# Sorted edges of three words, read between the first and the second convolution, and a third tile buffer for the later three

## The chip, the cores and the metric

The kernel runs on one core of a Trainium2 chip, as one program. The metric is the device time of one execution in microseconds. Of three executions of the kernel before, the median was 10872.27 us (10849.06 to 10873.46). A separate execution was recorded by the profiler; all rows below come from it.

## The reference

A graph of 6250 nodes and 106250 directed edges (50000 random pairs in both directions, and a loop at each node) goes through four residual blocks, each behind a layer norm and a relu:

```
x += attention(h, src, dst)                 # softmax over the edges into a node, 4 heads of 8
x += five graph convolutions (h @ W, sum over edges of h[src] * dis[src] * w * dis[dst], norm over all nodes, relu)
x += dHdx @ J.T - dHdx @ D.T                # gradient of a small edge network, forward and backward over all edges
x += relu([h, mean of h over incoming edges] @ W + b)
```

Features are 32 wide between the blocks and 64 wide inside the convolutions. All is float32.

## The kernel before

Nodes are padded to 6400 (128 partitions of 50), edges to 106496 (128 partitions of J = 832). Sums over edges are made in two ways. Where the value on an edge is a product of node values, the kernel builds a dense matrix of nodes by nodes in DRAM and multiplies it: `cells_w` holds the weights, `cells_c` the number of edges between two nodes, `cells_t` the same, transposed. Each is filled by 832 indirect puts on POOL, each of 128 single words, one per partition. Where the value is made on the edge itself, rows are fetched by index, scanned and put back, again 832 indirect DMAs on POOL for a pass.

A convolution (`dense_pe`, L615) multiplies 50 tiles of `cells_w`, each 128 x 6400 words (3200 KB), by the layer's rows, and adds a 51st tile, `HOT`, for runs of edges that cross a partition. SP loads the tiles (`tiles_sp`, L603) into the arena's buffers `TILE[0..2]` in the order of the table `DENSE` (L371), whose second column is the number of buffers of a stage: three for gcn1, gcn2 and mean, two for gcn3, gcn4, gcn5, hsum and dh1. A load waits until PE has done the tile that was in its buffer. Ahead of the 51st tile PE waits for two small copies on DVE (`beyond_dve`, L640). DVE then takes the sums out of PSUM, norms them over all nodes, and PE makes the next layer's rows.

The counts need equal edges side by side, so edges are sorted by source: DVE, PE and ACT work out each edge's place (`rank_dve`), and POOL puts each edge's record to its place in the DRAM tensor `sorted` (`sort_pool`, L952), 832 puts. A record has four words: source, target, weight and the edge's number. ACT reads the sorted records back into `E4` (`cells_act`, L1140), and DVE makes from them the addresses and values of `cells_c` and `cells_t` (`cells_dve`, L1066), with two short trips through DRAM for runs that cross partitions. `E4` starts at word 12800 of the arena, which is `TILE[2]`; its records are read until `cells_turned`.

The order on each engine is the order of the code. On DVE `cells_dve` stands between gcn2 and gcn3, on ACT `cells_act` stands behind gcn2's norm. POOL's order: puts of `cells_w`, sort, puts of `cells_c`, puts of `cells_t`, fetches of a2 (with 50 puts of ka's rows behind the sixth group of 16), puts of `xd`. SP loads the tiles of gcn1 to gcn5, waits until all puts of `cells_c` have landed, and loads the halves of `cells_c` for the second block's attention ("attend"). SP's table of ka (`t_ka`) is written when ka is made, and POOL puts ka's rows only then.

Of the kernel before, what the change touches and what calls it, by code (L numbers as in the profile page):

```python
# [24 lines left out]
DUMP = NR  # L25
HALF, QUARTER = NR // 2, NR // 4
LATE = 2.0 ** 20
GROUP = 4
# [47 lines left out]
def build(nc, x_in, src_in, dst_in, src_t_in, w_in, weights_in, vectors_in, out):  # L76
    ctx = ExitStack()
    with ctx:
# [8 lines left out]
        S = Semaphores()  # L87
# [4 lines left out]
        def dram(name, shape, dt=F32):  # L92
            return nc.dram_tensor(name, shape, dt).ap()
# [31 lines left out]
        sums = sb("sums", [P, 256])  # L125
# [37 lines left out]
        def region(at, n):  # L163
            assert at + n <= SIZE
            return arena[:, at:at + n]
# [44 lines left out]
        XQ, XK = dram("xq", (ER, 32)), dram("xk", (ER, 128))  # L210
        A2E, DE, XD = dram("a2_edges", (EP, 64)), dram("d_edges", (EP, 64)), dram("xd", (EP, 64))
        TB = {n: dram("t_" + n, (NR, f)) for n, f in (("kv", 64), ("q", 32), ("a2", 64), ("ka", 128))}
        SORTED = dram("sorted", (EP + 2, 4))
        ROW = {n: dram("row_" + n, (1, NR)) for n in ("dis", "count_d", "count_s", "a_src", "a_dst", "start")}
        SPILL = dram("spill", (P, 6500))
        KEEP = {n: dram("keep_" + n, (P, HALF)) for n in ("k0", "k1")}
# [20 lines left out]
        hot_hi = [region(18440 + b * 104, 102).bitcast(BF16) for b in range(2)]  # L237
        counted = region(18648, NT)
        starts = region(18700, NT)
        SDWE = region(39836, 4 * J)  # L240
        pos_q = region(43164, J + GROUP).bitcast(I32)

        LONG = 1024
# [25 lines left out]
        ZERO = region(37092, 2048)  # L269
        ENDS41, ATTN, TMP2, HN2, DEN = (region(a, n) for a, n in ((4096, 2050), (6146, 1664), (7810, 1664), (9474, 1664), (11138, 200)))  # L270

        E4 = region(12800, 4 * (J + 2))
        EQS, EQD, SUM_C = region(16136, J + 1), region(16970, J + 1), region(17804, J)
        INTS = region(16136, J).bitcast(I32)
        cell_d, cell_s = (region(32100 + k * J, J).bitcast(I32) for k in range(2))
        val_c = region(33764, J)
        INT2 = region(34596, J).bitcast(I32)
# [88 lines left out]
        for name, n in STEPS:  # L366
# [1 line left out]
            total += n  # L368


        DENSE = [("gcn1", 3, NT + 1), ("gcn2", 3, NT + 1), ("gcn3", 2, NT + 1), ("gcn4", 2, NT + 1), ("gcn5", 2, NT + 1),  # L371
                 ("hsum", 2, NT), ("dh1", 2, NT), ("mean", 3, NT)]
        TAKES, taken = {}, [0] * TILES
        for name, n, tiles in DENSE:
# [61 lines left out]
        def put(pool, table, index, source):  # L436
            return pool.indirect_dma_start(table, bass.IndirectOffsetOnAxis(ap=index, axis=0), source, None)  # L437
# [516 lines left out]
        def sort_pool(pool):  # L954
            for c in range(J):
                if c % GROUP == 0:
                    pool.wait_ge(S["places_made"], c // GROUP + 3)
                put(pool, SORTED, pos_q[:, GROUP + c:GROUP + c + 1], SDWE[:, 4 * c:4 * c + 4]).then_inc(S["sorted"], 16)


        def network():
# [104 lines left out]
        def cells_dve(dve):  # L1066
            dve.wait_ge(S["zeroed"], 16 * 2 * NT)
            dve.wait_ge(S["xk_filled"], 16 * 52)
            dve.wait_ge(S["sorted_read"], 16 * 5)
            dve.memset(ONES_J, 1.0)  # L1070
            dve.memset(LAST_J, 0.0)
            dve.tensor_scalar(INT2, E_I2, PITCH - 1, None, ALU.bitwise_and)
            e4 = E4.rearrange("p (j k) -> p j k", k=4)
            now, before = slice(1, J + 2), slice(0, J + 1)
            here = slice(1, J + 1)
            dve.tensor_tensor(EQS, e4[:, now, 0], e4[:, before, 0], ALU.is_equal)
            dve.tensor_tensor(EQD, e4[:, now, 1], e4[:, before, 1], ALU.is_equal)
            dve.tensor_copy(edge_keys[:, 0:1], e4[:, 1, 0:1])
            dve.tensor_copy(edge_keys[:, 1:2], e4[:, J, 0:1])
            dve.tensor_copy(OS.ends[:, 0:1], e4[:, 0, 0:1])  # L1080
            dve.tensor_copy(OS.ends[:, 1:2], e4[:, J + 1, 0:1])
            dve.drain()
            dve.tensor_copy(OS.same[:], EQS[:, 0:J])
            dve.tensor_tensor(EQD, EQD, EQS, ALU.mult)
            dve.tensor_copy(DUMP_D, INT2)
            dve.drain()
            dve.tensor_tensor_scan(SUM_C, EQD[:, 0:J], ONES_J, 0.0, ALU.mult, ALU.add)
            dve.tensor_tensor_scan(LEAD, EQD[:, 0:J], LAST_J, 1.0, ALU.mult, ALU.add)
            dve.tensor_scalar(INTS, E_I2, 13, None, ALU.arith_shift_right)
            dve.drain()  # L1090
            for k, a in enumerate((SUM_C[:, J - 1:J], LEAD[:, J - 1:J], EQD[:, 0:1])):
                dve.tensor_copy(sums[:, k:k + 1], a)
            ready(dve, "run_ends")

            dve.tensor_scalar(LAST_J, EQD[:, 1:J + 1], -1.0, 1.0, ALU.mult, ALU.add)
            dve.tensor_scalar(DUMP_S, INTS, float(DUMP), None, ALU.add)
            dve.drain()
            dve.tensor_tensor(PICK, e4[:, here, 0], DUMP_S, ALU.subtract)
            dve.tensor_tensor(PICK2, e4[:, here, 1], DUMP_D, ALU.subtract)
            dve.drain()  # L1100
            dve.tensor_tensor(PICK, PICK, LAST_J, ALU.mult)
            dve.tensor_tensor(PICK2, PICK2, LAST_J, ALU.mult)
            dve.drain()

            part_of = lambda k, a, b: CARRIES[0:1, k * P + a:k * P + b]
            dve.wait_ge(S["carry_moved"], 16 * 2)
            dve.memset(CARRIES[0:1, 3 * P:5 * P], 0.0)
            dve.drain()
            for k in range(2):
                dve.tensor_tensor(part_of(3 + k, 1, P), part_of(2, 1, P), part_of(k, 0, P - 1), ALU.mult)  # L1110
            dve.drain()
            dve.tensor_tensor_scan(part_of(5, 0, P), part_of(4, 0, P), part_of(3, 0, P), 0.0, ALU.mult, ALU.add)
            ready(dve, "carries_made")
            dve.tensor_tensor(INTS, PICK, DUMP_S, ALU.add)
            dve.tensor_tensor(INT2, PICK2, DUMP_D, ALU.add)
            dve.drain()
            dve.tensor_scalar(cell_d, INTS, 13, None, ALU.logical_shift_left)
# [12 lines left out]
            dve.tensor_tensor(INTS, PICK, DUMP_S, ALU.add)  # L1130
            dve.tensor_tensor(INT2, PICK2, DUMP_D, ALU.add)
            dve.drain()
            dve.tensor_scalar(cell_s, INTS, 13, None, ALU.logical_shift_left)
            dve.tensor_copy(dst_s, e4[:, here, 1])
            dve.tensor_copy(at_d, e4[:, here, 3])
            dve.drain()
            dve.tensor_tensor(cell_s, cell_s, INT2, ALU.bitwise_or)
            ready(dve, "cells_turned")

        def cells_act(act):  # L1140

            act.wait_ge(S["sorted"], 16 * J)
            e4 = E4.rearrange("p (j k) -> p j k", k=4)
# [128 lines left out]
        def _(dve):  # L1272
# [46 lines left out]
            edges = SDWE.rearrange("p (c k) -> p c k", k=4)  # L1319
            for i in range(13):  # L1320
                at = slice(64 * i, 64 * i + 64)
                dve.wait_ge(S["edges_turned"], 2 * i + 1)
                dve.tensor_copy(lo_q[:, at], bank[i % 2][:, 0:64])
                dve.tensor_copy(hi_q[:, at], bank[i % 2][:, 64:P]).then_inc(S["edges_taken"], 1)
                dve.wait_ge(S["edges_turned"], 2 * i + 2)
                dve.tensor_copy(edges[:, at, 1], bank[2 + i % 2][:, 0:64])
                dve.tensor_copy(edges[:, at, 2], bank[2 + i % 2][:, 64:P]).then_inc(S["edges_taken"], 1)
            dve.drain()
            dve.scalar_tensor_tensor(src_q, hi_q, float(P), lo_q, ALU.mult, ALU.add)
            dve.drain()  # L1330
            dve.tensor_copy(edges[:, :, 0], src_q)
            dve.tensor_copy(edges[:, :, 3], SDW_I)

            dve.wait_ge(S["cols_turned"], 1)
            dve.tensor_copy(vec_cols[:, 0:29], bank[4][:, 0:29])
# [151 lines left out]

            dve.wait_ge(S["dis_read"], 16 * 6)
            for layer, f in GCN.items():
                if layer == 3:  # L1490
                    cells_dve(dve)
                beyond_dve(dve, layer, f)
                await_dense(dve, f"gcn{layer}")
# [281 lines left out]
        def _(act):  # L1775
# [20 lines left out]
            rank_act(act)  # L1796
            for layer in range(1, 6):
                norm_act(act, layer, FM if layer < 5 else FM[:, 0:QUARTER], relu=layer < 5)
                if layer == 2:
                    cells_act(act)  # L1800
            deviation_act(act, 3)
            weigh_act(act, "attend", a_src)
# [332 lines left out]
        def _(sp):  # L2135
# [20 lines left out]
                sp.dma_start(R[f][EP:EP + P, :], ZERO[:, 0:f]).then_inc(S["filled"], 16)  # L2156
                sp.dma_start(R[f][EP + P:EP + P + 1, :], ZERO[0:1, 0:f]).then_inc(S["filled"], 16)
            for r in (0, EP + 1):
                sp.dma_start(SORTED[r:r + 1, :], side[0][0:1, 0:4]).then_inc(S["filled"], 16)
# [160 lines left out]
```

## Time and profile before

| what | value |
|---|---|
| median of three executions | 10872.27 us |
| profiled execution | 10879.9 us |
| its span | 10878.1 us |
| POOL busy | 6484.7 us (60%), 6251 instructions |
| PE busy | 5112.5 us (47%) |
| DVE busy | 4613.1 us (42%) |
| ACT busy | 2850.8 us (26%) |
| DMA, mean over the span | 247 GB/s |

Times are in microseconds from the span's start. An engine's busy time leaves out waits and the issue of DMAs by SP and ACT; an indirect DMA on POOL counts as busy while POOL writes its descriptors, and lands later. "idle before <-releaser" names what ended the idle time ahead of an instruction; "issue" means that nothing shown in the profile did.

### The profile page before, as it was taken

The page shows a single profiled execution, that of the slowest core. Times are in us where ns is not written, and L with a number is a line of the kernel's source. Part 1 is how long each engine was busy: PE and PEld are TensorE (multiplying, and loading weights), DVE is VectorE, ACT ScalarE, POOL GpSimd, SP SyncE. Part 2 cuts the span into 40 slices and gives each one's busy share as a digit, 9 for nine tenths or more (in the row PEclk, how much of TensorE's full clock was granted, in tenths as well). Part 3 has the DMA queues.
Part 4 walks back from the last instruction along what each step waited for, and adds up shares of the span by engine and source line. Part 5 has one row for each costly group of instructions (what it writes and reads, how often), then busy time and mean ns, then how long its engine had stood idle before and what let it go on. Part 6 is the DMA issues. An engine that isn't in the chain of part 4 may idle for free. (4 is left out here: it accounts for less than half of the span.)

```text
span 10878.1 us, 89264 instructions
## 1 busy us (share of the span) xinstructions
PE 5112.5 (47%) x33607; PEld 2495.0 (23%) x33607; DVE 4613.1 (42%) x6087; ACT 2850.8 (26%) x2186; POOL 6484.7 (60%) x6251
## 2 busy tenths in 40 slices
PE   1000069972577767553676542433203330177755
PEld 0000058860122222211122112333201000122222
DVE  5677767750000010004997005877501003299930
ACT  0111100000000000004997003555300005299920
POOL 4777677776565757777888777877776770100000
PEclk5555555556798888766999766666656665589977
DMA  5665479999998988883555963544415773265568
GB/s 193 223 215 207 146 193 351 349 349 382 425 392 366 360 315 355 345 342 115 194 182 171 388 239 139 194 171 175 150 46 197 289 283 141 80 205 180 190 279 357
DMA packets 747820, 2685.47 MB, mean 247 GB/s; under 512 B 195960, under 2 KB 405995, under 8 KB 664792
## 3 DMA queue, kind: packets, MB, share of 16 engines
q1 hardware_dynamic: 517666, 2380.87, 57.2%
q0 software_dynamic: 213744, 171.80, 6.3%
q10 hardware_dynamic: 16070, 128.24, 2.9%
q8 instruction: 216, 3.54, 0.1%
q14 instruction: 124, 1.02, 0.0%
HBM read 1913.69 MB, written 766.75 MB: 246 GB/s over the span
## 5 line engine op out<-in xcount | busy, mean ns | idle before, releaser
L626 PE MATMUL ps<-arena 128*32 128x400 f32 (+2 forms) x12200 | 2133.4, 707 | 1759.4 <-DMA arena<-cells_w 900.9
L789 PE MATMUL ps<-arena 128*33 128x400 f32 x6400 | 1220.9, 529 | 678.1 <-DVE arena L780 676.7
L626 PEld LDWEIGHTS ps<-arena 128*32 128x32 f32 (+1 forms) x12200 | 644.0, 153 | 3243.7 <-issue 1470.9
L437 POOL DMA_INDIRECT cells_t<-arena x832 | 1083.5, 1302 | 297.3 <-issue 297.3
L434 POOL DMA_INDIRECT arena<-t_a,arena x832 | 947.1, 1138 | 253.4 <-issue 253.4
L437 POOL DMA_INDIRECT sorted<-arena x832 | 811.7, 976 | 475.4 <-issue 475.4
L437 POOL DMA_INDIRECT cells_c<-arena x832 | 822.1, 988 | 384.9 <-issue 312.2
L437 POOL DMA_INDIRECT cells_w<-arena x832 | 812.3, 976 | 302.7 <-issue 302.7
L437 POOL DMA_INDIRECT xd<-arena x832 | 823.7, 990 | 260.9 <-issue 253.4
L434 POOL DMA_INDIRECT arena<-t_kv,idx x832 | 816.3, 981 | 257.9 <-issue 253.2
L774 DVE TENSOR_TENSOR arena<-arena 128x1600 f32<-128x1600 f32 x400 | 728.1, 1820 | 215.8 <-DMA arena<-cells_c 131.8
L644 DVE COPY carry<-ps 64x128 f32<-64x128 f32 (+1 forms) x5 | 1.5, 295 | 1863.6 <-PE ps L626 1863.5
L780 DVE SCALAR_TENSOR_TENSOR arena<-arena 128x1600 f32<-128x1600 f32 x400 | 730.2, 1825 | 33.3 <-issue 2.2
L789 PEld LDWEIGHTS ps<-arena 128*33 128x33 f32 x6400 | 363.1, 116 | 1533.6 <-issue 795.9
L763 ACT ACTIVATE arena<-arena,half 128x1600 f32<-128x1600 f32 x400 | 651.6, 1629 | 27.9 <-issue 0.3
L1215 ACT ACTIVATE norm_cols<-norm_cols 128x1 f32<-128x1 f32 x5 | 1.0, 203 | 2474.3 <-DVE norm_cols L1197 2474.3
L558 DVE TENSOR_TENSOR_SCAN arena<-ps,arena 128x512 f32<-128x512 f32 (+2 forms) x494 | 591.4, 1263 | 7.7
L844 PE MATMUL ps<-arena 128*128 128x50 bf16 x832 | 72.3, 219 | 1052.6 <-DVE arena L832 1052.6
L765 ACT ACTIVATE arena<-arena 128x1600 f32<-128x1600 f32 x300 | 456.1, 1520 | 0.0
L941 PE MATMUL ps<-arena,packT 128*128 128x50 f32 x1664 | 434.9, 412 | 0.0
L941 PEld LDWEIGHTS ps<-arena,packT 128*128 128x128 f32 x1664 | 434.7, 336 | 0.0
L553 DVE SCALAR_TENSOR_TENSOR arena<-carry,m,arena 128x1 f32<-128x1 f32 (+1 forms) x52 | 14.3, 276 | 978.7 <-ACT arena L540 976.4
(515 smaller groups left out, 8021.6 us busy)
## 6 DMA issues: line engine op xcount, KB each, us to landing
arena<-cells_w SPq DMA_DIRECT2D x250, 3200.0 KB
arena<-cells_c SPq DMA_DIRECT2D x100, 3200.0 KB
cells_w<-arena SPq DMA_DIRECT2D x50, 3200.0 KB, 20.5
cells_c<-arena SPq DMA_DIRECT2D x50, 3200.0 KB
cells_t<-arena SPq DMA_DIRECT2D x50, 3200.0 KB
arena<-cells_c SPq DMA_DIRECT2D x100, 1600.0 KB, 6.7
arena<-cells_t SPq DMA_DIRECT2D x50, 3200.0 KB
arena<-cells_t SPq DMA_DIRECT2D x100, 1600.0 KB, 6.6
```

The lines of the kernel that those rows point to most:

```text
L434: return pool.indirect_dma_start(dst, None, table, bass.IndirectOffsetOnAxis(ap=index, axis=0))
L437: return pool.indirect_dma_start(table, bass.IndirectOffsetOnAxis(ap=index, axis=0), source, None)
L553: dve.scalar_tensor_tensor(first, kept[:, at:at + f], m0[:] if goes_on is None else goes_on, first, ALU.mult, ALU.add)
L558: dve.tensor_tensor_scan(to[:, piece], mask[:, 0:n * CJ], buf[:, piece], 0.0, ALU.mult, ALU.add)
L626: mm = pe.matmul(bank[base + k][g * f:(g + 1) * f, 0:m], rows_of, tile[:, g * width + at:g * width + at + m], start=first, stop=last, skip ...
L763: last = act.activation(EXPO[b], TANH[b], ACT.Exp, scale=0.5, bias=half[:])
L765: last = act.activation(TANH[b], TANH[b], ACT.Square)
L774: last = dve.tensor_tensor(groups_of(EXPO[b]), groups_of(EXPO[b]), piece_of(PART[p], h), ALU.mult)
L780: dve.scalar_tensor_tensor(TANH[b], TANH[b], -1.0, EXPO[b], ALU.add, ALU.mult).then_inc(S["weighed"], 1)
L789: last = pe.matmul(bank[4 * kind + 2 * h + c][64 * g:64 * g + 33, 0:400], own[:, t, :], moving[:, at:at + 400], start=t == 0, stop=t == NT ...
L844: last = pe.matmul(COUNTING, hot_lo[k % 2][:, i * P:(i + 1) * P], hot_hi[k % 2][:, i * (NT + 1):i * (NT + 1) + NT], start=False, stop=True ...
L941: pe.matmul(to[:, 0:NT], packT[k % 2][:, i * P:(i + 1) * P], snap[k % 2][:, i * NT:(i + 1) * NT], start=True, stop=True, skip_group_check= ...
```

## The change

The sorted record loses the weight, which nothing read there, and has three words. Its SBUF copies move: `SDE` takes the place of `SDWE`, and `E3` (2502 words from 22400, inside `FM`, the normed features) that of `E4` in `TILE[2]`; the scratch tensors of `cells_dve` move with it, some now in place of `cells_d` and `val_c`. As `FM` is free only between the second layer's products and its norm, `cells_dve` stands ahead of gcn2's end on DVE and `cells_act` behind gcn1's norm on ACT, with one more wait there. `DENSE` gives gcn3, gcn4 and gcn5 three buffers. The comparison with the record behind a partition's last one becomes an operation of its own (`apart`).

```diff
-        SORTED = dram("sorted", (EP + 2, 4))
+        SORTED = dram("sorted", (EP + 2, 3))
-        SDWE = region(39836, 4 * J)
+        SDE = region(40668, 3 * J)
-        E4 = region(12800, 4 * (J + 2))
-        EQS, EQD, SUM_C = region(16136, J + 1), region(16970, J + 1), region(17804, J)
-        INTS = region(16136, J).bitcast(I32)
+        E3 = region(22400, 3 * (J + 2))
+        EQS, EQD, SUM_C = region(32932, J), region(35428, J), region(33764, J)
-        DENSE = [("gcn1", 3, NT + 1), ("gcn2", 3, NT + 1), ("gcn3", 2, NT + 1), ("gcn4", 2, NT + 1), ("gcn5", 2, NT + 1),
+        DENSE = [("gcn1", 3, NT + 1), ("gcn2", 3, NT + 1), ("gcn3", 3, NT + 1), ("gcn4", 3, NT + 1), ("gcn5", 3, NT + 1),
-                put(pool, SORTED, pos_q[:, GROUP + c:GROUP + c + 1], SDWE[:, 4 * c:4 * c + 4]).then_inc(S["sorted"], 16)
+                put(pool, SORTED, pos_q[:, GROUP + c:GROUP + c + 1], SDE[:, 3 * c:3 * c + 3]).then_inc(S["sorted"], 16)
+            apart = sums[:, 8:10]
-            dve.tensor_tensor(EQS, e4[:, now, 0], e4[:, before, 0], ALU.is_equal)
-            dve.tensor_tensor(EQD, e4[:, now, 1], e4[:, before, 1], ALU.is_equal)
+            dve.tensor_tensor(EQS, e4[:, here, 0], e4[:, before, 0], ALU.is_equal)
+            dve.tensor_tensor(EQD, e4[:, here, 1], e4[:, before, 1], ALU.is_equal)
+            dve.tensor_tensor(apart, e4[:, J, 0:2], e4[:, J + 1, 0:2], ALU.not_equal)
-            dve.tensor_scalar(LAST_J, EQD[:, 1:J + 1], -1.0, 1.0, ALU.mult, ALU.add)
+            dve.tensor_scalar(LAST_J[:, 0:J - 1], EQD[:, 1:J], -1.0, 1.0, ALU.mult, ALU.add)
+            dve.tensor_tensor(LAST_J[:, J - 1:J], apart[:, 0:1], apart[:, 1:2], ALU.max)
...
             act.wait_ge(S["sorted"], 16 * J)
-            e4 = E4.rearrange("p (j k) -> p j k", k=4)
+            act.wait_ge(S["fm_made"], STEP["nm2"] + 7)
+            e4 = E3.rearrange("p (j k) -> p j k", k=3)
...
-                dve.tensor_copy(edges[:, at, 1], bank[2 + i % 2][:, 0:64])
-                dve.tensor_copy(edges[:, at, 2], bank[2 + i % 2][:, 64:P]).then_inc(S["edges_taken"], 1)
+                dve.tensor_copy(edges[:, at, 1], bank[2 + i % 2][:, 0:64]).then_inc(S["edges_taken"], 1)
...
             for layer, f in GCN.items():
-                if layer == 3:
+                if layer == 2:
                     cells_dve(dve)
...
                 norm_act(act, layer, FM if layer < 5 else FM[:, 0:QUARTER], relu=layer < 5)
-                if layer == 2:
+                if layer == 1:
                     cells_act(act)
```

On DVE, between the end of gcn1 and the end of gcn2, in the kernel before: the copies of L1513 make gcn2's rows, L644 and L646 are the two copies for the 51st tile of gcn2, and L1173 starts its norm.

```order
L1513 TENSOR_TENSOR arena<-ps,dis 128x512 [waits fm_made] x6
L1513 TENSOR_TENSOR arena<-ps,dis 128x128 [waits fm_made]
L644 COPY carry<-ps 64x128 [waits tile_done1]
L646 COPY spread_carry<-ps 128x64 [waits beyond_turned]
L1173 SCALAR_TENSOR_TENSOR arena,norm_cols<-ps,arena 128x458 [waits tile_done2]
```

The same place in the changed kernel, where the lines are L1514 for the rows, L643 and L645 for the two copies and L1070 to L1138 for `cells_dve`.

```order
L1514 TENSOR_TENSOR arena<-ps,dis 128x512 [waits fm_made] x6
L1514 TENSOR_TENSOR arena<-ps,dis 128x128 [waits fm_made]
L1070 MEMSET arena 128x832 [waits sorted_read,xk_filled,zeroed]
L1071 MEMSET arena 128x832
...
L1138 TENSOR_TENSOR arena<-arena 128x832
L643 COPY carry<-ps 64x128 [waits tile_done1]
L645 COPY spread_carry<-ps 128x64 [waits beyond_turned]
L1175 SCALAR_TENSOR_TENSOR arena,norm_cols<-ps,arena 128x458 [waits tile_done2]
```

All 42 rows of `cells_dve`, the first of which waits for the sorted edges, now stand ahead of the two copies of gcn2 that they stood behind; before, they stood ahead of those of gcn3.

On ACT, around the reads of the sorted edges in the kernel before: L1215 and L1217 are a layer's norm, first gcn2's, then gcn3's.

```order
L1217 ACTIVATE arena<-arena,norm_cols 128x3200 [waits norm_made]
L1215 ACTIVATE norm_cols<-norm_cols 128x1 [waits graph_var]
L1217 ACTIVATE arena<-arena,norm_cols 128x3200 [waits norm_made]
L1145 DMA arena<-sorted 128x3328 [waits sorted]
L1146 DMA arena<-sorted 128x4
L1147 DMA arena<-sorted 127x4
```

The same in the changed kernel, where L1217 and L1219 are the norm: first gcn1's, then, behind nine DMAs, gcn2's.

```order
L1219 ACTIVATE arena<-arena,norm_cols 128x3200 [waits norm_made]
L1147 DMA arena<-sorted 128x2496 [waits fm_made,sorted]
L1148 DMA arena<-sorted 128x3
L1149 DMA arena<-sorted 127x3
L1150 DMA arena<-sorted 1x3
L1151 DMA ends_s<-sorted 127x1
L1154 DMA carry_rows<-sums 128x3x1 [waits made]
```

The reads stand one norm earlier, have three words a record, and wait for gcn2's rows besides the sort.

## Rows read from the trace of the kernel before

**Rows 1.** The page: POOL by slices of the span, and the chain that ended last.

```profile
POOL 4777677776565757777888777877776770100000
...
POOL 18%; ACT 7%; issue 6%; DMA 4%; ACTq 3%; PE 2%; DVE 1%; DVEq 1%; POOLq 0%; SPq 0%
```

**Rows 2.** Timeline of POOL, 2600 to 5000: start, us, instruction [idle before it].

```profile
2735.58 0.97 POOL L437 DMA_INDIRECT sorted<-arena  x1 [44.33 <-issue]
...
2937.28 0.97 POOL L437 DMA_INDIRECT sorted<-arena  x1 [58.18 <-issue]
...
3109.29 0.97 POOL L437 DMA_INDIRECT sorted<-arena  x1 [25.54 <-issue]
...
3311.43 0.97 POOL L437 DMA_INDIRECT sorted<-arena  x1 [58.54 <-issue]
...
3469.55 0.97 POOL L437 DMA_INDIRECT sorted<-arena  x1 [11.43 <-issue]
...
3623.61 0.97 POOL L437 DMA_INDIRECT sorted<-arena  x1 [10.47 <-issue]
...
3775.92 0.97 POOL L437 DMA_INDIRECT sorted<-arena  x1 [8.76 <-issue]
...
3900.49 2.30 POOL L437 DMA_INDIRECT cells_c<-arena  x1 [72.69 <-DVEq L202]
...
4982.92 0.97 POOL L437 DMA_INDIRECT cells_c<-arena  x1 [3.01 <-issue]
```

**Rows 3.** Timeline of DVE: ends of the convolutions, `cells_dve`, start of the attention.

```profile
2994.55 0.30 DVE L644 COPY carry<-ps 32x128 f32<-32x128 f32 x1 [603.82 <-PE ps L626]
...
3409.54 0.29 DVE L644 COPY carry<-ps 64x128 f32<-64x128 f32 x1 [379.11 <-PE ps L626]
...
3858.16 0.75 DVE L1070 MEMSET arena<- 128x832 f32 x1 [413.94 <-DMA ends_s<-sorted]
...
3911.20 0.29 DVE L644 COPY carry<-ps 64x128 f32<-64x128 f32 x1
...
4405.89 0.29 DVE L644 COPY carry<-ps 64x128 f32<-64x128 f32 x1 [458.03 <-PE ps L626]
...
4861.84 0.30 DVE L644 COPY carry<-ps 32x128 f32<-32x128 f32 x1 [422.55 <-PE ps L626]
...
5043.08 1.83 DVE L774 TENSOR_TENSOR arena<-arena 128x1600 f32<-128x1600 f32 x1 [131.78 <-DMA arena<-cells_c]
```

**Rows 4.** Timeline of ACT: the first scores of the attention.

```profile
4920.36 1.63 ACT L761 ACTIVATE arena<-arena,a_src 128x1600 f32<-128x1600 f32 x1 [19.22 <-DMA arena<-row_a_dst]
```

**Rows 5.** Timeline of POOL: the first put of ka's rows.

```profile
6541.70 1.01 POOL L437 DMA_INDIRECT xk<-arena,start_s  x1 [0.30 <-issue]
```

**Rows 6.** Timeline of SP's queue: ka goes to DRAM.

```profile
6452.18 0.32 SPq L2237 DMA_DIRECT2D t_ka<-arena  x1
```

**Rows 7.** Timeline of ACT's queue: the longest issue among the reads of the sorted edges.

```profile
3835.43 20.23 ACTq L1148 DMA_DIRECT2D arena<-sorted  x1
```

**Rows 8.** Waits, 2585 to 5040: engine, line, what for; us in total, times, longest.

```profile
DVE arena L1107 <- DMA arena<-carry_rows: 9.4, 1, 9.4
...
DVE arena L1121 <- DMA sums<-carry_rows: 7.6, 1, 7.6
```

**Rows 9.** Busy time by stretch: ..., PEclk, DMA share, GB/s; across gcn1's end.

```profile
3000.00:3050.00 50.00, 38.05 (x358) 22.08 (x352) 15.84 (x41) 3.26 (x2) 38.73 (x38) 0.86 0.60 242
```

**Rows 10.** DMA queues, 2800 to 3000 (q0 is POOL's, q1 SP's): packets, MB, share.

```profile
q1 hardware_dynamic: 3712, 84.51, 99.2%
q0 software_dynamic: 3537, 0.23, 1.3%
```

**Rows 11.** The same, 4120 to 4320.

```profile
q1 hardware_dynamic: 3136, 71.68, 88.2%
q0 software_dynamic: 4640, 0.08, 1.7%
```

More of the change, by code:

```diff
@@ L1072, in cells_dve @@
             dve.tensor_scalar(INT2, E_I2, PITCH - 1, None, ALU.bitwise_and)
-            e4 = E4.rearrange("p (j k) -> p j k", k=4)
-            now, before = slice(1, J + 2), slice(0, J + 1)
-            here = slice(1, J + 1)
-            dve.tensor_tensor(EQS, e4[:, now, 0], e4[:, before, 0], ALU.is_equal)
-            dve.tensor_tensor(EQD, e4[:, now, 1], e4[:, before, 1], ALU.is_equal)
+            e4 = E3.rearrange("p (j k) -> p j k", k=3)
+            here, before = slice(1, J + 1), slice(0, J)
+            dve.tensor_tensor(EQS, e4[:, here, 0], e4[:, before, 0], ALU.is_equal)
+            dve.tensor_tensor(EQD, e4[:, here, 1], e4[:, before, 1], ALU.is_equal)
+            dve.tensor_tensor(apart, e4[:, J, 0:2], e4[:, J + 1, 0:2], ALU.not_equal)
             dve.tensor_copy(edge_keys[:, 0:1], e4[:, 1, 0:1])
@@ L1082, in cells_dve @@
             dve.drain()
-            dve.tensor_copy(OS.same[:], EQS[:, 0:J])
+            dve.tensor_copy(OS.same[:], EQS)
             dve.tensor_tensor(EQD, EQD, EQS, ALU.mult)
@@ L1086, in cells_dve @@
             dve.drain()
-            dve.tensor_tensor_scan(SUM_C, EQD[:, 0:J], ONES_J, 0.0, ALU.mult, ALU.add)
-            dve.tensor_tensor_scan(LEAD, EQD[:, 0:J], LAST_J, 1.0, ALU.mult, ALU.add)
-            dve.tensor_scalar(INTS, E_I2, 13, None, ALU.arith_shift_right)
+            dve.tensor_tensor_scan(SUM_C, EQD, ONES_J, 0.0, ALU.mult, ALU.add)
+            dve.tensor_tensor_scan(LEAD, EQD, LAST_J, 1.0, ALU.mult, ALU.add)
+            dve.tensor_scalar(cell_d, E_I2, 13, None, ALU.arith_shift_right)
             dve.drain()
@@ L1093, in cells_dve @@
             ready(dve, "run_ends")
-            dve.tensor_scalar(LAST_J, EQD[:, 1:J + 1], -1.0, 1.0, ALU.mult, ALU.add)
-            dve.tensor_scalar(DUMP_S, INTS, float(DUMP), None, ALU.add)
+            dve.tensor_scalar(LAST_J[:, 0:J - 1], EQD[:, 1:J], -1.0, 1.0, ALU.mult, ALU.add)
+            dve.tensor_tensor(LAST_J[:, J - 1:J], apart[:, 0:1], apart[:, 1:2], ALU.max)
+            dve.tensor_scalar(DUMP_S, cell_d, float(DUMP), None, ALU.add)
             dve.drain()
@@ L1113, in cells_dve @@
             ready(dve, "carries_made")
-            dve.tensor_tensor(INTS, PICK, DUMP_S, ALU.add)
+            dve.tensor_tensor(cell_d, PICK, DUMP_S, ALU.add)
             dve.tensor_tensor(INT2, PICK2, DUMP_D, ALU.add)
             dve.drain()
-            dve.tensor_scalar(cell_d, INTS, 13, None, ALU.logical_shift_left)
+            dve.tensor_scalar(cell_d, cell_d, 13, None, ALU.logical_shift_left)
             dve.drain()
@@ L1129, in cells_dve @@
             dve.drain()
-            dve.tensor_tensor(INTS, PICK, DUMP_S, ALU.add)
+            dve.tensor_tensor(cell_s, PICK, DUMP_S, ALU.add)
             dve.tensor_tensor(INT2, PICK2, DUMP_D, ALU.add)
             dve.drain()
-            dve.tensor_scalar(cell_s, INTS, 13, None, ALU.logical_shift_left)
+            dve.tensor_scalar(cell_s, cell_s, 13, None, ALU.logical_shift_left)
             dve.tensor_copy(dst_s, e4[:, here, 1])
-            dve.tensor_copy(at_d, e4[:, here, 3])
+            dve.tensor_copy(at_d, e4[:, here, 2])
             dve.drain()
@@ L1142, in cells_act @@
             act.wait_ge(S["sorted"], 16 * J)
-            e4 = E4.rearrange("p (j k) -> p j k", k=4)
+            act.wait_ge(S["fm_made"], STEP["nm2"] + 7)
+            e4 = E3.rearrange("p (j k) -> p j k", k=3)
             part_rows = lambda a: SORTED[a:a + (EP if a < J else EP - J), :].rearrange("(p j) k -> p j k", j=J)
@@ L1318, in _ @@
             ready(dve, "digits_made")
-            edges = SDWE.rearrange("p (c k) -> p c k", k=4)
+            edges = SDE.rearrange("p (c k) -> p c k", k=3)
             for i in range(13):
@@ L1331, in _ @@
             dve.tensor_copy(edges[:, :, 0], src_q)
-            dve.tensor_copy(edges[:, :, 3], SDW_I)
+            dve.tensor_copy(edges[:, :, 2], SDW_I)
             dve.wait_ge(S["cols_turned"], 1)
@@ L2158, in _ @@
             for r in (0, EP + 1):
-                sp.dma_start(SORTED[r:r + 1, :], side[0][0:1, 0:4]).then_inc(S["filled"], 16)
+                sp.dma_start(SORTED[r:r + 1, :], side[0][0:1, 0:3]).then_inc(S["filled"], 16)
             upto_sp(sp, OD)
```

## The prediction

> **What bounds the kernel now.** I read the page first: the chain that ended last names POOL's indirect DMAs before anything else, and POOL is the one engine that is busy five tenths or more in every slice from the second to the 33rd of 40 [rows 1]. POOL works through runs of 832 puts or fetches: the cells of the weights, the sort, cells_c, cells_t, the fetches of a2, then xd. So I took the timeline of POOL next [rows 2]. In the stretch of the sort and of cells_c it waits for another engine once, 72.69 us for DVE, between the last sorted put (3900.49 - 72.69 = 3827.80) and the first cells_c put. All other idle time stands ahead of every 113th put of a run, and its length follows the tile loads that run beside it: 44 to 58 us beside gcn1 and gcn2 (three buffers), 25.54 where a pause between layers fell into it, 8.8 to 11.4 beside gcn3 (two buffers), 3.01 with no loads. A run of 832 is seven such blocks and 41 puts; the last 41 of the sort took 3827.80 - 3775.92 = 51.9 us, 1.27 us each, and 113 without a stop are 144 us.
>
> Then DVE [rows 3]. L644 opens the end of each convolution: 2994.55, 3409.54, 3911.20, 4405.89, 4861.84, so 415.0 us for gcn2 and 494.7 and 456.0 for gcn4 and gcn5. Ahead of gcn3's end DVE stood 413.94 us until the sorted edges were read, while PE ran gcn3; its period, 501.7, is only 7 us over gcn4's, so that wait cost little where it stood. The attention stage starts at 5043.08, after 131.78 us for cells_c, not for x1: ACT had its first scores at 4920.36 [rows 4]. So the convolutions have slack against POOL there. Later they have more: POOL needs ka at its first xk put, 6541.70, and ka was made by 6452.18, 89.5 us sooner [rows 5, 6].
>
> **Part 1: the sort's end.** gcn2's tiles are all loaded near 3402 and two tiles of gcn3 follow; then the third buffer waits for gcn2's last product, and that for DVE. At that point 71 puts of the block begun at 3311.43 are out, so 42 + 113 + 113 + 41 = 309 remain, at least 393 us. DVE would reach gcn2's end at 3409.54 and stands in `cells_dve` instead. DMA is idle meanwhile, so three stops (11.43, 10.47, 8.76) shrink to 3.01 each: 21.6 us, sort done at 3806 (from 3797, all stops gone, to 3828, none shorter).
>
> **Part 2: from sort to cells.** The 72.7 us hold one read that blocked ACT's queue for 20.23 us [rows 7] and 9.4 + 7.6 us in which DVE waited for the carries to travel through DRAM [rows 8]; these were loaded queues. Idle, I take 18 and 15 us off, estimates just under the rows: 40 us, cells_c starts at 3846. Bounds: 0 to 37 us off, 3833 to 3901 with part 1. The three-word edges change no count of puts, and blocks of 16-byte and of 4-byte puts last the same beside two buffers (3623.61 - 3469.55 = 154 us; cells_c 4982.92 - 3900.49 = 1082.4 us in seven, 155 each), so 12 bytes are taken at nothing. Thirteen copies fewer at the start are worth some 2 us; one tiny compare and one maximum more on DVE are under 0.5 us.
>
> **Part 3: the convolutions.** DVE frees itself 3911.20 - 3900.49 = 10.7 us after cells_c starts: gcn2's L644 moves from 3409.54 to 3857, 447 us later. ACT's norm of gcn2 and PE's last tile queue behind it, and SP's loads behind PE. From there three layers follow at gcn2's 415.0: gcn5's L644 at 5102 against 4861.84. ACT's first scores came 58.5 us behind that, so 5160, and DVE could start the attention at about 5166. The third buffer does give back 79.7 + 41 us on gcn4 and gcn5, and 87 on gcn3 (501.7 to 415), 208 in all; the wait takes 447.
>
> **Part 4: cells_c beside three buffers.** Before, these puts ran beside gcn4 and gcn5 with two buffers and then beside nothing. Now they run beside three layers with three. Full blocks there: 2937.28 - 2735.58 = 201.7 and 3311.43 - 3109.29 = 202.1; the one with a pause between layers 172.0. In such a pause the DMA share fell to 0.60 [rows 9]. The traffic tells why: between 2800 and 3000 POOL's queue moved 3537 packets beside 3712 of the tiles, one for one [rows 10], beside two buffers 4640 against 3136 [rows 11]. At 113 puts in 154 us the latter is 31.6 packets a put; 3537 packets are then 112 puts in 200 us, 1.79 each, and 113 take 202. POOL issues faster than that, and stops until its queue is served.
> The Trainium skill, "DMA: Bandwidth & Descriptors", section "Queues, rings and completion order", says that a DMA engine takes turns between the queues that have work, a whole packet at a time. By that rule alone, with 22.8 KB a tile packet, 424 GB/s over 16 engines and two put packets per engine and put, a block is an estimated 194 us, and the shift below would be about 40 us smaller; the trace agrees with the turns and has 202 for the block, which I use.
> From 3846: the first block has some 50 us without saturating loads (gcn3's first product starts about 36 us after L644), so like a pause and a little more, 180, to 4026; 202 to 4228; gcn3 ends inside the next, 172, to 4400; 202 to 4602; 172 to 4774; 202 to 4976; in the seventh the loads end near 5090, 148, to 5124; 41 puts more, to 5176. Before it ended at 5034.8 (seven blocks, 4982.92, and 41 x 1.27). Shift 141, rounded with some slow puts beside norms to 143. The attention would start at 5043.08 + 143 = 5186, 20 us behind what x1 allows.
>
> **Sum.** -21.6 (sort) - 33 (read and carries) + 197 (cells_c lasts 1330 instead of 1134) = +143. Behind the attention's start nothing changes: cells_t starts with it as before, and POOL, a2 and ka all move by the same. -2 at the start gives +141. The profiled execution took 10879.9 us (span 10878.1); the median shown is 7.6 us lower, and the shift is added to it: 10872 + 141 = 11013.
>
> **Rivals.**
> *B: cells_c keeps the two-buffer pace.* Then it ends at 3846 + 1082 + 52 = 4980 and x1 decides: attention at 5166, 123 us later. POOL, with cells_t begun early, is ready ahead of time, and waits at the xk puts for ka: 123 - 89.5 = +34, so 10904. For it: stops are rows of one run, the sort's, and cells_c was never seen beside three buffers. Against: both runs had the same stops beside two, and the packets alternate one for one.
> *C, faster: three buffers make the layers quicker than gcn2 was.* Its place is the three periods behind 3857, its price three us a us, if B's pace holds too. ka then allows 3857 + 3p + 64 - 5043 - 89.5 = 3p - 1211, so from p = 403.7 down the kernel gains; at 395, -26 us, 10844. For it: the layers start with three tiles resident. Against: gcn2 did so too, and its queue filled 99.2% of the DMA time beside it [rows 10].
> *D, later still: nothing is won back from the idle DMA and the pauses give no relief.* cells_c starts at 3900 (+54), and two blocks last 202 instead of 172 (+60): +255, 11127. For it: the 72.7 us were measured once. Against: one block with a pause was 172.
> That the change doesn't do what it says, as the sort could be over when gcn2 ends, is excluded by the 309 puts left.
>
> **How the numbers follow.** Forecast 0.82, B 0.09, C 0.05, D 0.04. 0.3% is 33 us, about what a measurement of this kernel can tell from no change. The forecast and D are slower, C faster, B stands on the edge, half slower and half the same: faster 0.05, same 0.04, slower 0.91. The forecast's own range: cells_c's start 13 us sooner to 54 later, one block more or less with relief (30 us), 194 instead of 202 (40), which gives 10940 to 11085 with the ends joined in part; B, C and D lie outside, 0.18 in all.
>
> **What would show it.** In the changed profile: DVE standing in `cells_dve` from about 3030 to 3815, with gcn2's L644 near 3857 and gcn3, gcn4, gcn5 some 415 apart behind it; PE and SP's queue idle from 3420; the sort over near 3806 with stops near 3; about 40 us between sort and cells_c; stops of 25 to 58 us ahead of each 113th cells_c put; the attention waiting for cells_c, by little. Wrong would be: stops near 10 in cells_c (B), periods under 404 (C), an attention that waits for x1, or anything behind 5200 that isn't merely moved.

## The result: 1.5% slower, and the profile after

The changed kernel takes 11038.76 us (median of eight executions, 11031.14 to 11046.88) against 10872.87 (eight, 10849.06 to 10882.89): ratio 1.0154, 95% interval 1.0143 to 1.0165, or 166 us more. The forecast was 11013, in a range of 10940 to 11085. The profiled execution took 11035.69 us; its span is 11033.9 against 10878.1, 155.8 more; executions of one kernel differ by up to 34 us. Three rows of slices from the page of the changed kernel, one slice 276 us, and the engines' shares of the chain that ended last:

```profile
PE   1000069953572077754677551433302330167655
...
PEclk5555555556796599976989775666656665589977
DMA  5566489999994099996555883545414773255568
...
POOL 17%; ACT 7%; issue 6%; DMA 4%; ACTq 3%; PE 2%; DVE 1%; DVEq 1%; POOLq 0%; SPq 0%
```

In the 14th slice, 3586 to 3862 us, PE does almost nothing, TensorE's granted clock stands at 0.5 (the 1.2 GHz level), and the DMA engines carry almost nothing: gcn2 stands still until the sort is over and read. In the four slices behind it the DMA engines are full: gcn3 to gcn5, with three buffers. The chain names POOL first of all, as before [rows 1]. DVE's timeline gives the same in times (start, us, instruction, idle before it; L643 is the kernel before's L644):

```profile
2990.74 0.30 DVE L643 COPY carry<-ps 32x128 f32<-32x128 f32 x1 [601.67 <-PE ps L625]
...
3813.65 0.75 DVE L1070 MEMSET arena<- 128x832 f32 x1 [789.21 <-DMA ends_s<-sorted]
...
3852.50 0.29 DVE L643 COPY carry<-ps 64x128 f32<-64x128 f32 x1
...
4267.13 0.29 DVE L643 COPY carry<-ps 64x128 f32<-64x128 f32 x1 [378.95 <-PE ps L625]
...
4680.80 0.29 DVE L643 COPY carry<-ps 64x128 f32<-64x128 f32 x1 [379.04 <-PE ps L625]
...
5094.73 0.30 DVE L643 COPY carry<-ps 32x128 f32<-32x128 f32 x1 [377.86 <-PE ps L625]
...
5204.77 1.82 DVE L773 TENSOR_TENSOR arena<-arena 128x1600 f32<-128x1600 f32 x1 [61.92 <-DMA arena<-cells_c]
```

Against [rows 3]: DVE waits 789 us for the sorted edges instead of 414, gcn2 ends at 3852.50 instead of 3409.54, and three layers 414.6, 413.7 and 413.9 apart follow, where gcn3 to gcn5 took 501.7, 494.7 and 456.0. PE's side of the wait, from its timeline:

```profile
3852.84 0.68 PE L633 MATMUL ps<-ident,carry 64*128 64x64 f32 x2 [448.60 <-DVE carry L643]
```

That wait of 448.6 us is the longest that the change brought to PE, and it is not what sets the time. The attention still waits for cells_c (61.92 us); x1, the features that the five convolutions lead to, was there earlier, as ACT's first scores show, 4920.36 before [rows 4]:

```profile
5152.03 1.63 ACT L760 ACTIVATE arena<-arena,a_src 128x1600 f32<-128x1600 f32 x1 [19.34 <-DMA arena<-row_a_dst]
```

POOL's timeline holds the answer; only rows with more than 0.3 us of idle time ahead of them are shown, and further on the first put of ka's rows:

```profile
3311.94 0.97 POOL L436 DMA_INDIRECT sorted<-arena  x1 [58.27 <-issue]
...
3458.47 0.97 POOL L436 DMA_INDIRECT sorted<-arena  x1 [2.98 <-issue]
...
3605.05 0.97 POOL L436 DMA_INDIRECT sorted<-arena  x1 [2.96 <-issue]
...
3751.57 0.96 POOL L436 DMA_INDIRECT sorted<-arena  x1 [2.96 <-issue]
...
3843.03 1.90 POOL L436 DMA_INDIRECT cells_c<-arena  x1 [39.57 <-DVEq L202]
...
4035.30 0.97 POOL L436 DMA_INDIRECT cells_c<-arena  x1 [42.83 <-issue]
...
4236.83 0.97 POOL L436 DMA_INDIRECT cells_c<-arena  x1 [57.91 <-issue]
...
4418.02 0.97 POOL L436 DMA_INDIRECT cells_c<-arena  x1 [34.89 <-issue]
...
4619.52 0.96 POOL L436 DMA_INDIRECT cells_c<-arena  x1 [57.98 <-issue]
...
4789.36 0.97 POOL L436 DMA_INDIRECT cells_c<-arena  x1 [24.16 <-issue]
...
4990.96 0.97 POOL L436 DMA_INDIRECT cells_c<-arena  x1 [58.06 <-issue]
...
5144.43 0.97 POOL L436 DMA_INDIRECT cells_c<-arena  x1 [3.00 <-issue]
...
6702.06 1.02 POOL L436 DMA_INDIRECT xk<-arena,start_s  x1 [0.30 <-issue]
```

The sort's last three stops shrink to 3 us, and it ends at 3843.03 - 39.57 = 3803.5 instead of 3827.8 [rows 2]. cells_c starts 57.5 us sooner than before, and then stops as long as the sort did beside gcn1 and gcn2. Its seven blocks take 192.3, 201.5, 181.2, 201.5, 169.8, 201.6 and 153.5 us; with 41 puts more it ends near 5196, 1353 us after its start against 1134. So: -24 (sort), -33 (read and carries), +219 (cells_c) make +162 at the attention (5204.77 - 5043.08 = 161.7). At the xk puts the shift is 160.4 [rows 5], at the end of the span 155.8. The waits of the changed kernel, 2585 to 5250 (engine, line, what for; us in total, times, longest), name the place in one line, of which the kernel before has 312.2 us:

```profile
POOL cells_c L436 <- issue: 530.0, 831, 58.1
...
DVE arena L1108 <- DMA arena<-carry_rows: 5.7, 1, 5.7
```

The difference is 218 us of the 219 (both totals hold 0.3 us ahead of each put, some 247). The same line of the kernel before:

```profile
POOL cells_c L437 <- issue: 312.2, 831, 11.9
```

The DMA queues of the changed kernel inside one stop, 4170 to 4230 (packets, MB, share; q0 is POOL's, q1 SP's tiles):

```profile
q1 hardware_dynamic: 1114, 25.29, 98.8%
q0 software_dynamic: 1114, 0.02, 1.4%
```

One for one to the packet. [Rows 10] had 3712 against 3537 with the end of a stop in it (2937.28 [rows 2]), where POOL's queue had run empty; in these 60 us it never does. At 32 packets a put (7392 packets of 231 puts between 3450 and 3750, with nothing beside them), 1114 packets in 60 us are 1.72 us a put, slower than POOL's own 1.27.
The Trainium skill, "DMA: Bandwidth & Descriptors", section "Queues, rings and completion order", says that an engine alternates between the queues with work, a packet from each; the 1114 to 1114 agree with it. 113 puts at 1.72 are 194 us, what the prediction had worked out by that rule; the block has 201.5, of which 3 are the stop that also an idle DMA has, and some 4 stay unexplained.

### The profile page after: what moved, and what is told of

Same layout as the page of the kernel before. It is cut to its first block and busy times, and to the rows that moved or that the text cites. A ratio compares the mean times of both kernels' runs of the same rounds, so it can differ in the third digit from the quotient of the medians.

```text
span 11033.9 us, 89254 instructions
## 1 busy us (share of the span) xinstructions
PE 5002.1 (45%) x33607; PEld 2461.2 (22%) x33607; DVE 4607.9 (42%) x6076; ACT 2850.1 (26%) x2186; POOL 6476.1 (59%) x6251
## 5 line engine op out<-in xcount | busy, mean ns | idle before, releaser
L625 PE MATMUL ps<-arena 128*32 128x400 f32 (+2 forms) x12200 | 2047.4, 686 | 1642.2 <-DMA arena<-cells_w 777.5
L643 DVE COPY carry<-ps 64x128 f32<-64x128 f32 (+1 forms) x5 | 1.5, 295 | 1737.6 <-PE ps L625 1737.5
L1217 ACT ACTIVATE norm_cols<-norm_cols 128x1 f32<-128x1 f32 x5 | 1.0, 203 | 2708.3 <-DVE norm_cols L1199 2708.3
## 6 DMA issues: line engine op xcount, KB each, us to landing
arena<-cells_c SPq DMA_DIRECT2D x100, 3200.0 KB, 12.8
```

Source lines behind the costliest of these rows:

```text
L625: mm = pe.matmul(bank[base + k][g * f:(g + 1) * f, 0:m], rows_of, tile[:, g * width + at:g * width + at + m], start=first, stop=last, skip ...
```

## The experiments

Two theories stood against each other. **P**: POOL sets the time, either by its own puts, which take turns with whole tile rows, or by ka, for which it waits at the xk puts. **L**: the convolutions, ended late because gcn2 waits for the sorted edges, set it.

**two_buffers_late**: the changed kernel, the wait kept, the third buffer taken back.

```diff
-        ("gcn3", 3, NT + 1), ("gcn4", 3, NT + 1), ("gcn5", 3, NT + 1),
+        ("gcn3", 2, NT + 1), ("gcn4", 2, NT + 1), ("gcn5", 2, NT + 1),
```

> The changed kernel with two tile buffers again for gcn3, gcn4 and gcn5, the place of the cells kept between gcn1 and gcn2. Theory P (POOL's puts lose to a full queue of tiles, and POOL's chain or ka sets the time): the stops ahead of each 113th cells_c put fall from 25 to 58 us back to about 10, so cells_c ends near 3843 + 1082 + 52 = 4977 instead of 5197, though the layers are longer: gcn5's end opens at 3852 + 2 x 494.7 + 456 = 5297 instead of 5094.7. The attention then waits for x1 and starts near 5360, 155 us later than in the changed kernel, but POOL is ahead by then and only ka decides, whose 89 us of slack are used up: 11039 + 155 - 89 = 11105. Theory L (the late convolutions set the time, us for us): 11039 + 200 = 11240.

Measured 11110.22 us (11094.46 to 11120.6), ratio 1.0214 (1.0197 to 1.0231). The stops in cells_c fall to 4 to 13 us, and yet it is the slowest of all. Its POOL timeline, at the first put of ka's rows:

```profile
6779.98 1.01 POOL L436 DMA_INDIRECT xk<-arena,start_s  x1 [271.02 <-issue]
```

POOL is done 271 us early and stands until ka is made (its table goes out at 6779.23). Layers 491, 502.5 and 455.5 apart behind a gcn2 that ends at 3861.70 use up the 89.5 us that ka had in hand [rows 5, 6]. So in this kernel the late convolutions set the time, by way of ka and only beyond that slack: P's 11105 came, not L's 11240. In the changed kernel, ka is out at 6612.98, 89.1 us ahead of POOL, and the convolutions have no say.

**third_buffer_only**: the changed kernel, but `cells_dve` and `cells_act` back between gcn2 and gcn3; the third buffer stays.

```diff
-            act.wait_ge(S["fm_made"], STEP["nm2"] + 7)
+            act.wait_ge(S["fm_made"], STEP["nm3"] + 7)
...
-                if layer == 2:
+                if layer == 3:
                     cells_dve(dve)
...
-                if layer == 1:
+                if layer == 2:
                     cells_act(act)
```

> The changed kernel with the cells back between gcn2 and gcn3 (edges of three words in FM between the third layer's products and its norm), three tile buffers for all layers: the third buffer without the long wait in gcn2. Theory P: the sort now loses to the tiles of gcn3 as well and ends near 3891, cells_c starts near 3931 and, beside gcn4 and gcn5, ends near 5200; DVE waits for the sort in gcn3 for some 120 us; x1 allows the attention from about 4831, but it starts near 5208, as late as in the changed kernel: 11040 within 30. Theory L: the convolutions end 320 us sooner than in the changed kernel and 90 sooner than in the kernel before, so the time is 10872 or less.

Measured 11057.7 us (11053.0 to 11064.86), ratio 1.0172 (1.0156 to 1.0189). gcn3 waits for the sorted edges here (it ends 537.9 us behind gcn2, where gcn4 takes 414.6), yet gcn5 ends at 4776.77, 318 us sooner than in the changed kernel, and the kernel is 19 us slower than that one. The intervals of the two ratios just touch, but the traces have the same: the attention starts 16.6 us later, the xk puts 17.4. DVE's timeline:

```profile
5221.35 1.82 DVE L773 TENSOR_TENSOR arena<-arena 128x1600 f32<-128x1600 f32 x1 [395.58 <-DMA arena<-cells_c]
```

All that the convolutions gain is waited away: 395.58 us for cells_c. Its puts stop 42, 58, 34 and 58 us beside the tiles, and the sort's last three stops are 9.93, 58.31 and 37.03 now. L, which allowed 10872 at most, falls for the changed kernel. And with the third buffer given, the wait at gcn2 is worth some 17 to 19 us: the idle DMA lets the sort end 97 us sooner, and cells_c then meets more of the loads and loses 81 of them again (1353 us instead of 1272).

**two_buffers_early**: the kernel before, with two buffers for gcn1 and gcn2 as well.

```diff
-        DENSE = [("gcn1", 3, NT + 1), ("gcn2", 3, NT + 1),
+        DENSE = [("gcn1", 2, NT + 1), ("gcn2", 2, NT + 1),
```

> The kernel before with two tile buffers for gcn1 and gcn2 too (two everywhere but in mean). Theory P: the sort's stops fall from 25 to 58 us to about 10, the sort ends near 3680 instead of 3828 and cells_c near 4884 instead of 5035; the convolutions end later, gcn5's end opens near 4980 instead of 4862, so that the attention starts for x1 near 5043, where it started before; POOL is then 150 us ahead and ka's slack of 89 us is won: 10872 - 89 = 10784. Theory L: slower by the 118 us of the convolutions, 10990.

Measured 10789.87 us (10773.05 to 10792.27), ratio 0.9925 (0.9908 to 0.9941). A buffer less makes the kernel faster, and P had the time within 6 us. POOL's timeline, start of cells_c and first put of ka's rows:

```profile
3742.97 2.32 POOL L437 DMA_INDIRECT cells_c<-arena  x1 [84.28 <-DVEq L202]
...
6436.35 1.01 POOL L437 DMA_INDIRECT xk<-arena,start_s  x1 [61.75 <-issue]
```

The sort ends 169 us sooner (3658.7), and POOL reaches xk so early that it waits 61.75 us for ka: the bound changes hands, which caps the gain.

**small_packets**: the changed kernel, each tile row of 25.6 KB loaded in pieces of 6.4 KB.

```diff
-                sp.dma_start(TILE[b], source, max_dma_last_dim=4 * NR)
+                sp.dma_start(TILE[b], source, max_dma_last_dim=NR)
```

> The changed kernel with each tile row of 25.6 KB loaded as four pieces of 6.4 KB, in all dense stages; bytes and buffers as they are. Theory P with turns packet by packet: a put's packets wait for a quarter of the bytes, so the stops beside three buffers fall under 10 us; the sort ends near 3680, cells_c starts near 3720 and ends near 4825; the layers keep their 415 us if smaller pieces load as fast, gcn5's end opens near 4972, the attention starts for x1 near 5035 and ka's slack is won: 10780, range 10740 to 10850. Rival (the stops belong to a full DMA as such, whatever the pieces): stops of 58 us stay and the time is 11039. If smaller pieces load slower, the layers' period tells by how much.

Measured 10779.92 us (10771.18 to 10784.91), ratio 0.9912 (0.9896 to 0.9929): 259 us less than the changed kernel, by one number. Queues of 3900 to 4100:

```profile
q1 hardware_dynamic: 13372, 83.02, 100.1%
q0 software_dynamic: 4878, 0.09, 1.8%
```

There are now 2.7 tile packets for each of POOL's, as POOL has no more to give: 4878 packets are 152 puts, 1.31 us each, its own pace. The tiles fill the DMA time as before, but a turn is a quarter as long. From POOL's timeline, a stop that had been 58 us:

```profile
3991.12 0.97 POOL L436 DMA_INDIRECT cells_c<-arena  x1 [6.06 <-issue]
```

Price: the layers are 424.2, 420.5 and 423.0 apart instead of 414, and from the xk puts to the end of the span it takes 4352.5 us instead of 4331.8. At xk POOL waits 125.64 us for ka, so here too the late convolutions set the time by way of ka, and the 58 us stops of the rival, which would have left 11039, are gone. P's 10780 came, in part by luck: the xk puts start 271.5 us sooner than in the changed kernel where 259 were expected, and the 21 us lost behind them were not in the forecast.

**third_small** takes both lessons: cells back between gcn2 and gcn3 (the edit of third_buffer_only), three buffers, pieces of 6.4 KB.

> The kernel with three tile buffers throughout and the cells between gcn2 and gcn3 (as in the run with the third buffer alone), each tile row now loaded as four pieces of 6.4 KB. Theory P: the sort's stops are about 6, so it ends near 3646 and DVE leaves the cells near 3730, before gcn3 ends; the layers follow at 423, gcn5's end opens near 4700 and x1 allows the attention from about 4765; cells_c runs from about 3720 to 4825 and decides; the attention starts near 4830, 375 us sooner than in the changed kernel, and all behind it moves along: 10664 within 25. If the layers alone set the time, x1's gain against the kernel before is 160 us: 10710.

Measured 10743.61 us (10739.62 to 10750.32), ratio 0.9873 (0.9856 to 0.989): 80 us over the forecast. The stops came as it had them (6.0 to 6.9 us), the hop from the last sorted put to the first put of cells_c (the read, DVE's work and the carries) did not. POOL's timeline:

```profile
3779.97 0.97 POOL L436 DMA_INDIRECT cells_c<-arena  x1 [128.42 <-DVEq L202]
```

128 us for what took 40 in the changed kernel and had been allowed 70; most of the rest is lost behind the xk puts (4348.7 us instead of 4331.8). ACT's queue shows where (start, time of the issue; L1150 is the fourth read of the sorted edges, L1154 and L1156 the first trip of the carries):

```profile
3657.33 0.34 ACTq L1147 DMA_DIRECT2D arena<-sorted  x1
...
3658.79 21.62 ACTq L1150 DMA_DIRECT2D arena<-sorted  x1
...
3744.34 0.40 ACTq L1154 DMA_DIRECT2D carry_rows<-sums  x1
3762.52 0.23 ACTq L1156 DMA_DIRECT2D arena<-carry_rows  x1
```

The read began at 3657 and DVE could start on it at 3732.76, 75 us later; the first carry took 18 us to DRAM. ACT's transfers now share the engines with three buffers' worth of tiles. In the changed kernel, with idle DMA, the same queue's view has

```profile
3805.44 0.34 ACTq L1147 DMA_DIRECT2D arena<-sorted  x1
...
3806.86 4.22 ACTq L1150 DMA_DIRECT2D arena<-sorted  x1
```

and DVE started at 3813.65, 8 us after the first read; in the kernel before, L1148 took 20.23 [rows 7] and DVE started 24 us after the first read.

**third_half**: the same with pieces of 12.8 KB (`2 * NR`).

> The same with two pieces of 12.8 KB a row. By turns packet by packet a put waits, on each DMA engine, for two pieces, some 1.0 us in all, still under the 1.27 us in which POOL issues it: no queue builds up, stops of 6 to 10 us, and the layers' period between 415 and 423: 10664 within 25, as with 6.4 KB. If the length of the stops goes with the piece (58 us at 25.6 KB), they are near 29 here and cells_c and the sort together lose some 250 us against 6.4 KB in 14 blocks, of which those beside loads count: about 10850.

Measured 10805.0 us (10791.2 to 10808.68), ratio 0.9929 (0.9912 to 0.9946). The question on the stops is answered: 6.4 to 6.8 us beside full loads, not half of 58. With a turn half as long a put is served in an estimated 0.9 us (half of the 1.72), less than POOL's 1.27, so no backlog grows: the length of a stop follows the backlog, not the piece. The trace agrees: between 4160 and 4290 POOL's queue moved 3267 packets, 1.27 us a put, while the tiles had 99.2% of the DMA time. The forecast time missed by 141 us, most of it by the same hop, 125 us over the 70; POOL's row:

```profile
3844.98 0.97 POOL L436 DMA_INDIRECT cells_c<-arena  x1 [194.64 <-DVEq L202]
```

**before_small**: the kernel before with pieces of 6.4 KB and nothing else.

> The kernel before (two tile buffers for gcn3 to gcn5, edges of four words in the third buffer) with four pieces of 6.4 KB a row. Theory P: the sort ends near 3650, cells_c near 4825; gcn1 and gcn2 take 423 instead of 415, gcn3 does not wait for the sort any more, gcn5's end opens near 4860 and x1 allows the attention from about 4925, 118 us sooner than before; POOL has begun cells_t by then, and ka's slack of 89 us is won too: 10872 - 207 = 10665. If the layers alone set the time: 10890.

Measured 10699.54 us (10697.99 to 10704.82), ratio 0.9832 (0.9815 to 0.9849), 35 over P's forecast and far from L's. Between two buffers the hop is 75.31 us, as in [rows 2]; the stops are 3 to 7. Two things are missing in the forecast: gcn5 ends at 4872.24 instead of 4860, so that ka and the xk puts come 12 us late, and behind the xk puts it takes 4351.2 us, 15 more than before.

**third_late_small**: third_small with two buffers for gcn3 alone, so that the reads of the sorted edges meet fewer tile loads.

> The run with three buffers throughout and pieces of 6.4 KB took 10744 instead of the 10664 expected, and its trace has the difference ahead of cells_c: 128.4 us between the last sorted put and the first cells_c put instead of the 70 allowed for. This run gives gcn3, beside which the sorted edges are read, two buffers; gcn4 and gcn5 keep three. If the read and the carries stand behind a full tile queue there (theory P for ACT's queue), the 128 us fall to about 75 and cells_c starts near 3728 instead of 3780, gcn5's end opens near 4775, x1 allows the attention from about 4840, cells_c ends near 4836, the attention starts near 4848 instead of 4899, and the time is 10744 - 51 = 10693 within 20. If the 128 us belong to the order of the code or to the smaller pieces, they stay, and so does 10744.

Measured 10684.9 us (10678.64 to 10687.44), ratio 0.9826 (0.9808 to 0.9844): faster than both kernels. It stands 15 us under before_small, but the intervals of the two ratios overlap, so these two are not told apart. POOL's timeline at the start of cells_c:

```profile
3719.17 0.97 POOL L436 DMA_INDIRECT cells_c<-arena  x1 [68.04 <-DVEq L202]
```

And ACT's queue:

```profile
3658.97 7.50 ACTq L1150 DMA_DIRECT2D arena<-sorted  x1
```

The hop falls from 128 to 68 us, L1150 from 21.62 to 7.50, and 59 us of third_small's time go, 51 of them foretold. Only one table entry differs, so it was gcn3's third buffer that held up the reads.

| wait at gcn2 | buffers of gcn1, gcn2 / gcn3 / gcn4, gcn5 | piece, KB | time, us | set by, at the xk puts |
|---|---|---|---|---|
| no | 3 / 2 / 2 (before) | 25.6 | 10872.9 | POOL |
| yes | 3 / 2 / 2 | 25.6 | 11110.2 | ka |
| no | 3 / 3 / 3 | 25.6 | 11057.7 | POOL |
| yes | 3 / 3 / 3 (changed) | 25.6 | 11038.8 | POOL |
| no | 2 / 2 / 2 | 25.6 | 10789.9 | ka |
| yes | 3 / 3 / 3 | 6.4 | 10779.9 | ka |
| no | 3 / 3 / 3 | 12.8 | 10805.0 | POOL |
| no | 3 / 3 / 3 | 6.4 | 10743.6 | POOL |
| no | 3 / 2 / 2 | 6.4 | 10699.5 | POOL, ka 12 us ahead |
| no | 3 / 2 / 3 | 6.4 | 10684.9 | POOL |

The first four rows are the change taken apart: the wait alone costs 237 us, the buffer alone 185, both 166 and not the sum, since the third buffer shortens the layers that the wait had made late, and the wait lets the sort end sooner. All three keep the record of three words.

## Why the prediction was right, and where its sizes were off

*What bounds the kernel.* POOL, as said: the chain of the changed kernel still names POOL first, and third_buffer_only and two_buffers_early showed it by runs, the one by convolutions that end 318 us sooner for nothing, the other by a buffer less that gains 83. The forecast shift was 141 us, the measured one 166.

*Part 1*, the sort: forecast 3806, came 3803.5. The three stops fell to 2.97 each, as worked out; the other 2 to 3 us lie in the first block of the three, whose puts took 143.5 us without the stop instead of 146.7. The 2 us at the start, a term of the sum, are not seen on POOL: the block before begins at 3311.94 instead of 3311.43. That three words cost nothing holds: beside an idle DMA a block of the sort lasts 146.6 us (3458.47 to 3605.05), and one of single words in third_buffer_only 146.6 too (4868.15 to 5014.70).

*Part 2*, the hop: forecast 40, came 39.57, with some luck. L1150 issued in 4.22 us instead of 20.23 [rows 7], DVE's first wait for the carries was 5.7 instead of 9.4, the second is gone [rows 8]. From the first read to DVE's start 16 us went where 18 were taken, and from there to the first put 13 where 15 were; 4 more went between the last put and the first read (1.98 us instead of 6.10), which the forecast did not name.

*Part 3*, the convolutions: gcn2's end forecast 3857, came 3852.5; the layers 415.0, came 414; gcn5's end 5102, came 5094.7. The attention could have started near 5158 (5152.03 and the 6 us of the forecast's 5160 to 5166), 47 us ahead of cells_c, where 20 were expected; 8 of the 27 are the convolutions' earlier end, the rest is cells_c's delay.

*Part 4*, cells_c: this is the term that was mis-sized, 219 us instead of 197. Blocks beside full loads came as taken (201.5 for 202). Three others did not: the first 192 for 180, the third 181 for 172, the last 153.5 for 148. For the first, the loads did not stay away as long as taken. Busy time by stretch of the changed kernel (..., PEclk, DMA share, GB/s):

```profile
3853.00:3863.00 10.00, 8.07 (x30) 2.75 (x30) 1.78 (x6) 0.00 (x0) 7.56 (x9) 0.76 0.18 41
3863.00:3873.00 10.00, 1.17 (x4) 1.00 (x4) 7.79 (x24) 0.20 (x1) 8.27 (x6) 0.58 0.68 288
3873.00:3883.00 10.00, 6.77 (x120) 6.77 (x122) 2.13 (x4) 3.06 (x1) 7.73 (x8) 0.56 0.03 2
...
3893.00:3903.00 10.00, 10.00 (x56) 3.74 (x54) 0.00 (x0) 0.00 (x0) 7.56 (x9) 1.00 0.83 327
```

gcn2's last products free the buffers at once, and SP refills them (three loads issued from 3861.43) before gcn3's first product: a share of 0.68 in the middle of the 50 us that were counted as free. The last block met loads until about 5095 instead of 5090. The third block gained less from its pause than the fifth (181 and 170), and the trace has the pauses at different places, some 53 us into the third block and some 85 into the fifth:

```profile
4290.00:4300.00 10.00, 10.00 (x182) 10.00 (x180) 3.46 (x5) 0.00 (x0) 7.56 (x9) 0.76 0.06 12
...
4710.00:4720.00 10.00, 9.52 (x136) 7.30 (x138) 1.51 (x3) 0.00 (x0) 7.56 (x9) 0.50 0.02 2
```

This would follow if a pause lets POOL's queue catch up on what has gathered by then: at 1.72 us a put served against 1.27 issued, each us beside loads leaves some 0.35 us to be made up later, so 32 us more come to an estimated 11 us, the difference seen. The first block's pauses come early, when little has gathered. Two more blocks fit: the sort's 172.0 [rows 2] has its pause (about 3020) some 80 us in, and a block of third_buffer_only with 179.9 (4333.24 to 4513.09) some 55 us in. So where a pause falls seems to count, and not only that there is one, as the forecast had it; this is argued from four blocks, and no run tests it by itself.

*Behind the attention*: nothing was expected to change; the shift shrank by 5.9 us in the span, less than executions of one kernel differ by.

*The rivals.* B is wrong by its own mark: the stops are 24 to 58 us, not near 10. C's three periods are 414, not under 403.7. D's two points both failed, cells_c started at 3843 and two blocks had relief. The mechanism of B, though, exists one step further: two_buffers_late is where ka decides.

*The point left open*: why POOL stops ahead of exactly every 113th put. The count starts anew with each run of 832, the stop is 3 us with nothing beside it, and in the stop of 4178.9 to 4236.8 POOL's queue runs empty before POOL goes on (5 packets of it between 4234 and 4236). That the length follows the backlog, third_half and small_packets bear out; what ends at 113 is not shown.

## What to carry to other kernels

Where many small indirect DMAs run beside large loads, ask for their turn, not for bandwidth: here a third buffer for the loads, which shortened each convolution by 40 to 90 us, cost 185 us by itself, and loading the same bytes in pieces a quarter as long gave back 259 us of the changed kernel, for 2% on the loads and 21 us in the later stages. Before crediting a stage with a gain, look for what the next joint waits for and how far behind the second one is: the attention waited for cells_c, and ka had 89 us of slack, so in the changed kernel some 450 us of standing convolutions cost nothing and 210 us of faster ones gave nothing; with two buffers, where that slack was used up, the same wait cost 237 us. Take a change apart even when the forecast holds: with whole rows neither half of this one was worth having, and the wait was worth 17 to 19 us only beside the third buffer.

## What the runs showed of the hardware that was not expected

A stop at full loads could be taken away at a small price for the loads: with a quarter of the piece the tiles still came at 415 GB/s (83.02 MB in 200 us) and the stop fell from 58 us to 6.

Reads on ACT's queue (one of 128x2496 words and four short ones) take longer the more buffers of tiles SP loads beside them. From the first read of the sorted edges to DVE's start it took 8 us with idle DMA, 24 and 31 beside two buffers of whole rows (the kernel before, two_buffers_early), 20 and 25 beside two buffers of 6.4 KB pieces (third_late_small, before_small), but 75 beside three buffers of 6.4 KB pieces and 135 beside three of 12.8 KB. So beside two buffers the piece makes little difference, and beside three the longer piece took longer. Three buffers of whole rows were not seen there under load, as in third_buffer_only the sort ended in a pause. In which part of the path the reads are held, the traces do not tell.
